# A MetaFormer block on one core: the loads of X chunks five steps later in SyncE's list

## The chip, the cores and the metric

The kernel runs on one core of a Trainium2 chip. The metric is device time in microseconds from start to end of one execution. Before the change the median of three runs is 4773.16 us (4766.62 to 4779.44). Each number with decimals in a row of the trace is a time in microseconds from the start of one profiled execution.

## The reference

The input x has 32 images of 256 channels and 64 x 64 pixels (4096 tokens), in float32. For each image:

```
x = x + conv(ln_c(x))
    conv(z): pooled = mean of z over the pixels
             delta  = 2 sigmoid(w2 relu(w1 pooled + b1) + b2) - 1    # per channel: alpha, beta of two branches
             max over the two branches of z * a + b
t = tokens of x                                                      # 4096 x 256
t = t + ffn(ln_t(t))
    ffn(z): weights = z wr + br                                      # one router logit per token
            the 2047 tokens with the largest weights are chosen
            for these: y = (gelu(z w1 + b1) w2 + b2) * weight        # 256 -> 1024 -> 256
            y scattered back to their places, + z
```

`ln_c` and `ln_t` normalize each token over its 256 channels.

## The kernel before, in words

The work is a software pipeline over images. A period of 32 steps (about 143 us when all stages run) carries four images at once: while PE does the FFN of image b, image b+1 gets its top-k and its gathered rows, image b+2 its convolution, image b+3 its first load. A step is one eighth of an FFN chunk: a first product (6 matmuls, L575), a gelu on ACT (L667), a second product two steps behind (8 matmuls, L590). An image has four FFN chunks of 512 chosen tokens.

All the other work is put between these steps by a list. `plan` (L32 to L84) gives every job a step on each engine that takes part in it, from the constants in `AT` (L27); an engine takes its jobs strictly in the order of the steps and waits at each one for its semaphores. Equal places go in the order of the calls of `put`: RL, LX, ..., DO, then LT. The steps aren't times: an engine that waits at one job holds all that stand behind it. The jobs, with k for the chunk of 512 tokens (0 to 7) or of 512 chosen rows (0 to 3):

- LT k (SP, L344): 512 KB of the image's tokens into one of three buffers T. N1 k (DVE, L769) takes their statistics, NORM (ACT, L629) normalizes them.
- LX k (SP, L384): 512 KB of the image by channels into X, which has room for four chunks (`X_RING`, L21). From the fifth chunk on, and for all chunks of later images, SP waits first until the router logits of the chunk that held the place are out (`s_logit`, L382).
- CV k: PE transposes a chunk of T (L454), ACT and DVE form the two branches (L646, L819), DVE adds the result to X (L825). Only this last addition waits for LX.
- N2 k: PE transposes X back to tokens (L454) and forms the router logits (L539), ACT copies the tokens to T (L620), DVE takes the statistics (L776).
- TK, RANK: the top-k on DVE with small matmuls, which ends in the index of each token in the table of chosen rows. ZS k (DVE, L794) scales the tokens; DO k (SP, L389) writes them to the output.
- SC k (POOL, L421): 32 indirect DMAs per image scatter the rows of T into `x_table` in DRAM.
- RL k (SP, L398): 520 KB of the table, 512 chosen rows, into `rows`, of which there are two. SP waits for y of chunk k-2 (`s_y`, L396), and for k = 0 also until all 32 scatters have landed (`s_scat`, L393).
- XN k (ACT, L653): four instructions that normalize the rows into `un`. XT k: PE transposes `un` (L454), ACT and DVE split it into two parts (L660, L902). The FFN of the chunk starts from these.
- y of a chunk (DVE, L915) follows its second products; FS k (POOL, L433) scatters it to the output with four indirect DMAs.

CV, N2 and XT share two PSUM banks in turn: a transpose waits until the job that used the bank before has been read out (L456).

On SP, one period's list before the change is (the place is the step within the period): LX0 2, RL1 3, LX1 4.5, DO0 5.5, LX2 and DO1 7, DO2 8.5, LX3 9.5, DO3 10, RL2 11, DO4 and LT0 11.5, LX4 12, DO5 13, LT1 13.5, LX5 and DO6 14.5, LT2 15.5, DO7 16, LX6 17, LT3 17.5, RL3 19, LX7 and LT4 19.5, LT5 21.5, LT6 23.5, LT7 25.5, RL0 28 (of the next image). PE has N2 k, which gives the logits of chunk k, at step 15.5 + 2.5 k (modulo 32), and DVE has CV k at 14.5 + 2.5 k; both belong to the image of the LX in the list. ACT has XN3 at 21.5 and XN0 at 29.5; PE has XT one step behind XN. POOL has FS1 at 18.5, and behind it the eight SC at 18.5 to 25.5.

Of the kernel before, what the change touches and what calls it, by code (L numbers as in the profile page):

```python
# [24 lines left out]


AT = dict(LT=-84.5, LTd=2, N1=-80, N1d=2, N1M=-64.5, NORM=-63, NORMd=1.1, SUM=-54, SE=-53.5,  # L27
          CV=-50, N2=-48.5, CVd=2.5, LX=-62, N2M=-29.5, TK=-27, TKd=1.4, ZS=-27.5, ZSd=1.5, RANK=-15.8,
          SC=-13.5, SCd=1.0)


def plan(chunks, fchunks, steps):  # L32
# [3 lines left out]
    def put(stage, k, **at):  # L36
        for engine, step in at.items():
            periods, slot = divmod(int(round(2 * step)), 2 * steps)
            slots[engine][slot].append((stage, -periods, k))
# [8 lines left out]
    for k in range(chunks):  # L48
        t = AT["CV"] + AT["CVd"] * k
        put("LX", k, SP=AT["LX"] + AT["CVd"] * k)  # L50
        put("CV", k, PE=t, ACT=t, DVE=t + 0.5)
    for k in range(chunks):
# [34 lines left out]
def bank_uses(plan_, steps, offsets):  # L87

    uses = []
    for slot in range(2 * steps):  # L90
        for job in plan_["PE"][slot]:
            if job[1] in offsets and job[0] in ("XT", "N2", "CV", "NORM"):
                uses += [job + (h,) for h in range(2)]
# [3 lines left out]
def metaformer_kernel(nc, x, x_tokens, conv_w1, conv_b1, conv_w2, conv_b2, router_w, router_b, ffn_w1, ffn_b1,  # L97
# [27 lines left out]
    with ctx:  # L125
# [319 lines left out]
        def _(pe):  # L445
# [10 lines left out]
            def bank_of(p, job, h):  # L456

                last = p.bank_before(job + (h,))
                if last is not None:
                    kind, off, k, i = last  # L460
                    b = p.b + off
                    if kind == "N2":
                        pe.wait_ge(s_copied, 2 * CHUNKS * b + 2 * k + i + 1)
                    elif kind == "CV":
                        pe.wait_ge(s_max, 2 * CHUNKS * b + 2 * k + i + 1)
# [12 lines left out]
            def stage(p, job):  # L478
# [31 lines left out]
                elif kind == "SE2":  # L510
# [5 lines left out]
                    m.then_inc(s_se, 1)  # L516
                elif kind == "CV":
                    for h in range(HALVES):
# [93 lines left out]
        def _(act):  # L612
            def stage(p, job):
# [22 lines left out]
                elif kind == "SE3":  # L636
                    act.wait_ge(s_pre, b + 1)
                    nc.scalar.activation(delta[:], pre[:], ACT.Tanh, scale=0.5).then_inc(s_delta, 1)
                elif kind == "CV":
                    if k == 0:  # L640
# [355 lines left out]
```

## Time and profile before

| | before |
|---|---|
| median of three runs | 4773.16 us |
| the profiled execution | 4769.39 us, span 4767.6 us |
| PE busy | 4401.7 us, 92% |
| DVE, ACT, POOL busy | 62%, 48%, 32% |
| mean granted clock of TensorE | 0.966 |
| DMA | 615.36 MB, 129 GB/s on average |
| loads of T, of X | 256 each, 512.0 KB, 6.0 and 4.4 us to landing (median) |
| loads of `rows` | 128, 520.0 KB, 3.8 us to landing (median) |

The busy times are shares of the span and don't say by themselves what sets the time: an engine is busy also where it doesn't matter, and PE, busy 92%, is idle in places that repeat. The chain of waits goes back from the last instruction, at each step to what released it. The views by stretch and by engine then show one period.

### The profile page before, as it was taken

How to read it: one execution, taken by the hardware profiler on the slowest of the kernel's cores; microseconds unless marked ns; L12 is line 12 of the kernel's file. 1: busy time of each engine (PE TensorE's matmuls, PEld its weight loads, DVE VectorE, ACT ScalarE, POOL GpSimd, SP SyncE). 2: the span in 40 equal slices, each digit the busy share in tenths (PEclk: the TensorE clock that was granted, in tenths of full speed). 3: DMA queues.
4: the chain of work that ended last, by engine and by line, in shares of the span. 5: the costliest groups of instructions: out<-in, count | busy, mean ns of one | idle time of the engine just before them, and what ended most of it. 6: DMA issues, size and time to landing. Idle time of an engine off the chain costs nothing.

```text
span 4767.6 us, 83820 instructions
## 1 busy us (share of the span) xinstructions
PE 4401.7 (92%) x27204; PEld 3665.8 (77%) x27204; DVE 2967.9 (62%) x8881; ACT 2286.7 (48%) x4162; POOL 1526.2 (32%) x1541
## 2 busy tenths in 40 slices
PE   3499999999999999999999999999999999999989
PEld 2378777778777778777777878778777778878877
DVE  4766666666666666666666666666666666666531
ACT  2355554445554445554455554445544445555422
POOL 0232233332233332233332243332233332233331
PEclk8699999999999999999999999999999999999999
DMA  4443343443343443343443343443343443343221
GB/s 134 138 131 128 119 147 121 142 145 128 116 147 123 145 144 129 119 148 123 141 145 129 119 146 128 136 145 127 118 146 125 142 145 129 119 147 129 95 89 36
DMA packets 436395, 615.36 MB, mean 129 GB/s; under 512 B 42704, under 2 KB 314770, under 8 KB 435884
## 3 DMA queue, kind: packets, MB, share of 16 engines
q1 hardware_dynamic: 362156, 473.69, 31.3%
q0 software_dynamic: 73728, 135.56, 7.8%
q8 instruction: 235, 3.85, 0.4%
q14 instruction: 276, 2.26, 0.2%
HBM read 339.41 MB, written 337.64 MB: 142 GB/s over the span
## 4 chain that ended last, share of the span: by engine, by line
PE 80%; DMA 8%; DVE 4%; issue 3%; ACT 3%; SPq 1%; POOL 1%; DVEq 0%; ACTq 0%; POOLq 0%
PE psum L590 32%; PE psum L575 28%; PE psum L454 12%; DMA rows<-x_table 4%; DMA T<-x_tokens 4%; PE psum L539 3%; PE psum L489 2%; PE psum L588 1%; ACT un L653 1%; POOL x_table L421 1%; DVE branch L819 1%; DVE X L825 1%; DVE stats L769 1%; PE psum L476 1%; PE psum L500 1%
## 5 line engine op out<-in xcount | busy, mean ns | idle before, releaser
L590 PE MATMUL psum<-w,g 128*128 128x256 f32 x8192 | 1975.2, 381 | 0.0
L590 PEld LDWEIGHTS psum<-w,g 128*128 128x128 f32 x8192 | 1530.2, 190 | 242.2 <-issue 17.9
L667 ACT ACTIVATE g<-psum,fb 128x512 f32<-128x512 f32 x1024 | 702.7, 686 | 1632.4 <-PE psum L575 1632.0
L433 POOL DMA_INDIRECT out<-y_out,row_id x512 | 500.7, 978 | 2683.5 <-DVE y_out L915 2556.9
L421 POOL DMA_INDIRECT x_table<-T,index x1024 | 1024.3, 1000 | 554.5 <-issue 554.5
L575 PE MATMUL psum<-xs_hi,w_hi 128*128 128x512 f32 x2048 | 965.1, 471 | 7.4 <-issue 7.4
L575 PE MATMUL psum<-xs_hi,w_lo 128*128 128x512 f32 x2048 | 822.7, 402 | 0.0
L575 PE MATMUL psum<-xs_lo,w_hi 128*128 128x512 f32 x2048 | 821.5, 401 | 0.0
L819 DVE SCALAR_TENSOR_TENSOR branch<-psum,coef,branch 128x512 f32<-128x512 f32 x512 | 362.7, 749 | 736.3 <-ACT branch L646 735.9
L629 ACT ACTIVATE T<-T,offset,rstd 128x256 f32<-128x256 f32 x1024 | 528.4, 592 | 0.0
L769 DVE BATCH_NORM_STATS2 stats<-T 128x6 f32<-128x256 f32 x1024 | 358.2, 412 | 211.6 <-DMA T<-x_tokens 211.0
L575 PEld LDWEIGHTS psum<-xs_hi,w_hi 128*128 128x128 f32 x2048 | 396.1, 193 | 102.4 <-issue 27.7
L575 PEld LDWEIGHTS psum<-xs_lo,w_hi 128*128 128x128 f32 x2048 | 393.3, 192 | 95.1
L646 ACT ACTIVATE branch<-psum,coef 128x512 f32<-128x512 f32 x512 | 369.7, 773 | 157.2 <-PE psum L454 155.7
L575 PEld LDWEIGHTS psum<-xs_hi,w_lo 128*128 128x128 f32 x2048 | 396.3, 193 | 60.2
L776 DVE BATCH_NORM_STATS2 stats<-T 128x6 f32<-128x256 f32 x1024 | 359.5, 412 | 122.8 <-ACT T L620 121.1
L454 PE MATMUL psum<-ident,X 128*128 128x128 f32 x2048 | 298.1, 291 | 125.1 <-DVE X L825 95.0
L620 ACT COPY T<-psum 128x512 f32<-128x512 f32 x512 | 279.5, 588 | 277.8 <-PE psum L454 276.5
L454 PEld LDWEIGHTS psum<-ident,X 128*128 128x128 f32 x2048 | 254.0, 150 | 183.3 <-DVE X L825 64.9
L825 DVE SCALAR_TENSOR_TENSOR X<-branch,coef,X 128x512 f32<-128x512 f32 x512 | 359.7, 744 | 0.0
L653 ACT ACTIVATE un<-rows 128x256 f32<-128x256 f32 x512 | 264.9, 591 | 190.3 <-DMA rows<-x_table 190.3
L794 DVE TENSOR_SCALAR T<-T,z_scale,z_offset 128x256 f32<-128x256 f32 x1024 | 352.2, 407 | 1.2
(117 smaller groups left out, 3445.7 us busy)
## 6 DMA issues: line engine op xcount, KB each, us to landing
T<-x_tokens SPq DMA_DIRECT2D x256, 512.0 KB, 6.0
X<-x SPq DMA_DIRECT2D x256, 512.0 KB, 4.4
out<-T SPq DMA_DIRECT2D x256, 512.0 KB, 3.6
rows<-x_table SPq DMA_DIRECT2D x128, 520.0 KB, 3.8
x_table<-T,index POOLq DMA_INDIRECT x1024
out<-y_out,row_id POOLq DMA_INDIRECT x512, 3.6
T<-ffn_w SPq DMA_DIRECT2D x1, 1024.0 KB, 5.4
w<-ffn_w SPq DMA_DIRECT2D x1, 1024.0 KB, 7.8
```

Source lines behind the costliest of these rows:

```text
L421: pool.indirect_dma_start(x_table[q], IndirectOffsetOnAxis(ap=index[:, j:j + 1], axis=0), T[q][:, j, :], None, bounds_check=CHOSEN - 1, oo ...
L433: pool.indirect_dma_start(out, IndirectOffsetOnAxis(ap=row_id[r][:, i:i + 1], axis=0), y_out[r][:, i, :], None, bounds_check=ROWS - 1, oob ...
L454: return nc.tensor.matmul(out, src, ident[:], is_transpose=True, skip_group_check=True, **flags)
L575: m = nc.tensor.matmul(bank[:], w[:, half, h * P:(h + 1) * P], v[f % 2][:, half, :], start=(n == 0), stop=(n == 5))
L590: m = nc.tensor.matmul(y_ps[half][:, (i % 2) * C:(i % 2 + 1) * C], g[r][:, tokens(i, P)], w2[:, h, :], start=False, stop=(h == HB - 1), sk ...
L629: a = nc.scalar.activation(row, row, ACT.Identity, bias=offset1[:, j:j + 1], scale=rstd[0][:, j:j + 1])
L646: nc.scalar.activation(branch[h][:], p.bank(job, h)[:], ACT.Identity, bias=coef[:, h, 3:4], scale=coef[:, h, 2:3]).then_inc(s_branch, 1)
L667: nc.scalar.activation(g[g_place(p.q, s)][:], bank[:], ACT.Gelu_apprx_tanh, bias=fb1[:, h:h + 1]).then_inc(s_g, 1)
L769: ins = nc.vector.bn_stats(stats[0][:, j, :], T[q][:, j, 0:C])
L776: ins = nc.vector.bn_stats(stats[1][:, j, :], T[q][:, j, 0:C])
L819: nc.vector.scalar_tensor_tensor(branch[h][:], p.bank(job, h)[:], coef[:, h, 0:1], branch[h][:], ALU.mult, ALU.max).then_inc(s_max, 1)
L825: nc.vector.scalar_tensor_tensor(at, branch[h][:], coef[:, h, 1:2], at, ALU.add, ALU.add).then_inc(s_x2, 1)
```

## The change

```diff
-          CV=-50, N2=-48.5, CVd=2.5, LX=-62, N2M=-29.5, TK=-27, TKd=1.4, ZS=-27.5, ZSd=1.5, RANK=-15.8,
+          CV=-50, N2=-48.5, CVd=2.5, LX=-57, N2M=-29.5, TK=-27, TKd=1.4, ZS=-27.5, ZSd=1.5, RANK=-15.8,
```

`put("LX", k, SP=AT["LX"] + AT["CVd"] * k)` (L50) is the only use of the constant. The places of LX0 to LX7 within the period become 7, 9.5, 12, 14.5, 17, 19.5, 22 and 24.5. No other job moves, and the conditions for which SP waits stay as they are:

```
elif kind == "LX":
    if later(b, 1) or k >= X_RING:
        sp.wait_ge(s_logit, CHUNKS * b + k - X_RING + 1)
        settled(sp)
    sp.dma_start(X[:, :, tokens(k % X_RING)], xT[b, :, :, tokens(k)]
                 ).then_inc(s_xin[k % X_RING], DMA)
```

## Rows read from the trace of the kernel before

**Rows 1.** The page: engine totals, and the chain that ended last by engine.

```profile
PE 4401.7 (92%) x27204; PEld 3665.8 (77%) x27204; DVE 2967.9 (62%) x8881; ACT 2286.7 (48%) x4162; POOL 1526.2 (32%) x1541
...
PE 80%; DMA 8%; DVE 4%; issue 3%; ACT 3%; SPq 1%; POOL 1%; DVEq 0%; ACTq 0%; POOLq 0%
```

**Rows 2.** Waits, 700 to 4400 us: us in total, times, longest.

```profile
DVE stats L769 <- DMA T<-x_tokens: 164.9, 51, 6.0
ACT un L653 <- DMA rows<-x_table: 142.7, 26, 6.0
...
PE psum L454 <- DVE branch L819: 105.6, 26, 4.6
PE psum L454 <- DVE X L825: 33.6, 26, 2.0
```

**Rows 3.** Timeline of SP: start, us, issue; LX6, RL3, LX7, LT4 to 7, RL0.

```profile
2184.24 0.37 SPq L384 DMA_DIRECT2D X<-x  x1
...
2185.44 0.47 SPq L398 DMA_DIRECT2D rows<-x_table  x1
2201.38 0.37 SPq L384 DMA_DIRECT2D X<-x  x1
2202.00 2.69 SPq L344 DMA_DIRECT2D T<-x_tokens  x4
2223.65 0.34 SPq L398 DMA_DIRECT2D rows<-x_table  x1
```

**Rows 4.** Timeline of ACT, the idle time before in brackets: XN3 and XN0.

```profile
2191.69 2.07 ACT L653 ACTIVATE un<-rows 128x256 f32<-128x256 f32 x4 [5.40 <-DMA rows<-x_table]
...
2229.45 2.07 ACT L653 ACTIVATE un<-rows 128x256 f32<-128x256 f32 x4
```

**Rows 5.** Timeline of PE: XT3 and XT0 of the same period.

```profile
2195.27 1.97 PE L454 MATMUL psum<-ident,un 128*128 128x128 f32 x8 [3.97 <-DVE branch L819]
...
2233.06 1.04 PE L454 MATMUL psum<-ident,un 128*128 128x128 f32 x8
```

**Rows 6.** Busy time by stretch: us, PE, PEld, DVE, ACT, POOL, clock, DMA, GB/s.

```profile
2195.00:2196.00 1.00, 0.73 (x4) 0.73 (x5) 1.00 (x3) 0.67 (x2) 0.69 (x2) 0.50 0.18 64
2210.00:2211.00 1.00, 0.16 (x1) 0.00 (x0) 1.00 (x3) 0.00 (x0) 0.83 (x1) 1.00 1.09 386
```

**Rows 7.** Timeline of DVE: y of chunk 1.

```profile
2170.93 1.66 DVE L915 SCALAR_TENSOR_TENSOR y_out<-psum,rows 128x256 f32<-128x256 f32 x4
```

**Rows 8.** Timeline of POOL: first issue of an FS1, FS1, FS3, the next FS1.

```profile
312.89 0.97 POOL L433 DMA_INDIRECT out<-y_out,row_id  x1 [32.10 <-DVE y_out L915]
...
2173.47 0.97 POOL L433 DMA_INDIRECT out<-y_out,row_id  x1 [32.19 <-DVE y_out L915]
...
2252.20 0.97 POOL L433 DMA_INDIRECT out<-y_out,row_id  x1 [25.01 <-DVE y_out L915]
...
2316.74 0.97 POOL L433 DMA_INDIRECT out<-y_out,row_id  x1 [32.19 <-DVE y_out L915]
```

**Rows 9.** Timeline of POOL, last images: FS1, FS3, and the last FS1 before scatters.

```profile
4460.36 0.97 POOL L433 DMA_INDIRECT out<-y_out,row_id  x1 [32.14 <-DVE y_out L915]
4534.17 0.97 POOL L433 DMA_INDIRECT out<-y_out,row_id  x1 [20.64 <-DVE y_out L915]
...
4588.57 0.97 POOL L433 DMA_INDIRECT out<-y_out,row_id  x1 [21.92 <-DVE y_out L915]
```

**Rows 10.** Timeline of ACT, last images: two XN0.

```profile
4513.58 2.08 ACT L653 ACTIVATE un<-rows 128x256 f32<-128x256 f32 x4 [0.86 <-DMA rows<-x_table]
...
4641.46 2.08 ACT L653 ACTIVATE un<-rows 128x256 f32<-128x256 f32 x4 [16.40 <-DMA rows<-x_table]
```

**Rows 11.** Timeline of PE, last images: XT3 and XT0.

```profile
4480.18 1.23 PE L454 MATMUL psum<-ident,un 128*128 128x128 f32 x8 [1.94 <-DVE branch L819]
...
4516.22 1.04 PE L454 MATMUL psum<-ident,un 128*128 128x128 f32 x8
```

**Rows 12.** Timeline of DVE in the head: an N1 of the second image.

```profile
103.50 1.40 DVE L769 BATCH_NORM_STATS2 stats<-T 128x6 f32<-128x256 f32 x4 [5.06 <-DMA T<-x_tokens]
```

## The prediction

> **What bounds the kernel now.** I read the engine totals first: PE is busy 92% of the span, and in the chain of waits it holds 80%, with DMA second at 8% [rows 1]. A kernel on one engine should have no DMA in its chain, so the next view is who waited for whom over 26 equal periods (one period is one image, 143 us) [rows 2]. Two DMA waits repeat in every period: ACT waits 142.7 us for a load of `rows`, DVE 164.9 us for loads of T. PE itself waits 105.6 us for CV's bank (L819) and 33.6 us for X (L825). Those are 4.1 and 1.3 us per period; the reader is to see that they have the two DMA waits behind them.
>
> The queue of SP in one period says why [rows 3]. At 2184.24 SP issues LX6. It had been held there until the router logits of chunk 2 were out, because X has four places and the new chunk takes the place of that one. RL3, the load of the fourth chunk of gathered rows, stands behind it and goes out at 2185.44. Its own condition (y of chunk 1, L915) had been met at 2170.93 + 1.66 = 2172.6 [rows 7]. So RL3 is 12.8 us late. ACT, which takes its instructions in order, then sits 5.40 us before XN3 [rows 4]; CV3's branch stands behind XN3 on ACT, and PE's transposes XT3 wait for the bank that this branch must free: 3.97 us idle before 2195.27 [rows 5]. When PE resumes, the granted clock is 0.50, the lower of its two levels (1.2 GHz) [rows 6]: XT3 takes 1.97 us where the same eight transposes take 1.04 us at 2233.06 [rows 5]. That is 0.9 us, and I estimate 0.5 us more for the products behind it: 1.4 us for the clock. The four loads LT4 to LT7 wait behind LX7 until 2202.00 in the same way [rows 3], which holds DVE's N1 and, through it, the 1.3 us for X. Sum per period: 4.0 + 1.4 + 1.3 = 6.7 us.
>
> A second chain runs beside this and is nearly as long. Call F the issue of the first of four POOL scatters of y chunk 1 (2173.47) [rows 8]. Behind them POOL issues 32 scatters into x_table, and only when all have landed may SP issue RL0, at 2223.65 [rows 3], F + 50.18. PE needs these rows for XT0, at 2233.06 [rows 5], F + 59.59. ACT starts XN0 at 2229.45 [rows 4], without a wait before it: the rows had just come.
>
> **The change part by part.** One number moves eight jobs per image in SP's list; ACT, DVE, PE and POOL keep theirs.
>
> *What LX is moved past.* By the list in the code, the order from the middle of a period becomes DO7, LX4, LT3, RL3, LX5, LT4, LT5, LX6, LT6, LX7, LT7, RL0. No job is added, so issue time and bytes are as before. LX4 to LX7 keep their condition (logits of chunk k-4) and are issued at about the same moments, since that condition and not the place in the list held them; LX0 to LX3, whose places had long been free, come later. X chunk k is read by DVE at step 14.5 + 2.5k, and LX k now stands 7.5 steps earlier (33 us of a period of 32 steps); its transfer takes 4.4 us by the page's list of issues, so this lateness costs nothing. If that cover were gone, DVE would wait at L825. The DOs, now not held behind LX4 and LX5, go out earlier; nothing waits for them before the next period.
>
> *RL3* goes out at its own condition, 2172.6 instead of 2185.4. Even at the 6.25 us from issue to XN3 of this period [rows 3, 4] the rows are there at 2178.9, before ACT gets to XN3 at 2191.69 - 5.40 = 2186.29. The wait goes, and PE's 4.0 us and the clock's 1.4 us with it. *LT4 to LT7* go out up to 28 us earlier; the T wait of DVE goes, and PE's 1.3 us.
>
> *What is late next.* With 6.7 us gone PE would come to XT0 at about F + 59.59 - 6.7 = F + 52.9. But its rows depend on POOL, whose order and condition are unchanged: F, 36 scatters, landing, RL0, landing, XN0. So the new bound is when XN0 can start. The end of the kernel shows that chain uncovered, twice. With X loads and CV still running but no T loads, ACT waited 0.86 us for the rows and began XN0 at 4513.58, which is 53.22 after F = 4460.36. With no loads at all it began at 4641.46, 52.89 after F = 4588.57 [rows 9, 10]. Upper bound: RL0 at F + 50.18 plus the 6.25 us that RL3 took in traffic, F + 56.4. I take F + 53.5, next to the 53.22, since the burst of LT4 to LT7 that fell on the last third of the scatters is gone. XN0's four instructions take 2.08 us [rows 10], so XT0 starts at F + 55.6, and PE idles some 2.7 us before it.
>
> The Trainium skill, page "DMA: Bandwidth & Descriptors", section "Issuing engines are not separate DMA queues", speaks against this: transfers from all issuing engines share the same 16 DMA engines and interleave, so loads moved ahead may slow the scatters. By the two ends of the kernel, 52.89 without loads and 53.22 with X loads, sharing costs 0.3 us [rows 9, 10]; what the rule in full would make of it is the second rival.
>
> *Price of the new stall in the clock.* The nearest row is the same end: PE waited only 1.94 us before XT3 and the transposes took 1.23 us [rows 11]. From where it stopped (4478.24) to XT0 at 4516.22 are 37.98 us; the undisturbed stretch is 52.9 - 17.83 = 35.1 us, by 2195.27 - 3.97 = F + 17.83 [rows 5]. So a stall of 1.94 us cost 2.9 in all, 1.0 of it clock. Bounds for the clock's part are 0.9 and 2; I take 1.5.
>
> **The sum.** From the first F (312.89) to that at 4460.36 are 29 periods [rows 8, 9], 143.02 us each. From the FS3 row at 2252.20 to the next F are 64.54 us [rows 8], all PE work that the change doesn't touch; so F to FS3 is 78.48 on average. From XT0 to FS3 are 19.14 us in the steady period (2233.06 to 2252.20) and 17.95 at the end (4516.22 to 4534.17) [rows 5, 8, 9, 11]; I take 18.3. After the change F to FS3 is 55.6 + 18.3 + 1.5 = 75.4. Gain 3.1 us per period, times 29, 89 us. Of 6.7 us removed, less than half arrives.
>
> In the head, while image 0 is prepared and PE has no FFN work, DVE waits 5.06 us for an LT behind an LX [rows 12]; I count 5 us. The later waits of the head are covered by the first scatter. In the last periods there are no LX, and the wait for RL0 is there already: nothing.
>
> Against the profiled execution's own 4769.4 us (span 4767.6): 4769.4 - 94 = 4675. The median of three runs lies 3.8 us above that execution, which adds to the forecast: 4677 with half of it kept.
>
> **Rivals.**
>
> *All 6.7 us arrive*, if the scatters finish earlier than at the ends: 29 x 6.7 + 5 = 199, 4570 us. For it: the burst at 2202 is gone. Against: with no loads whatever XN0 came at F + 52.89, so XT0 can't be before F + 55.0. Chance 0.06.
>
> *The scatter chain grows (slower).* LT4 and LT5 now leave at about F, with RL3 and LX5. If their bytes went ahead of the scatters, XN0 would move: three transfers of 0.5 MB at the 386 GB/s that full engines show [rows 6] are 4 us, XN0 at F + 57.5. It decides from F + 56.6, where F to FS3 is again 78.5; beyond it every microsecond costs 29 us. At F + 57.5 that is 26 us slower, 4795 to 4800. Against: DO6, LT2 and DO7, which followed LX5 so far, now leave before F, so the traffic there is the same, and RL0 was at F + 50.18 under it. In the skill's page the rule names no price; by its interleaving alone the trace agrees, with 0.3 us. Chance 0.04.
>
> *RL3 isn't freed*, because something else in the list holds SP past 2186 (LX4 waits for chunk 0's logits, DO7 for DVE's last ZS): then 4769 to 4775, no change. Against: the condition of LX4 stands five steps (22 us) ahead of that of LX6, which was met at 2184.24 [rows 3], so near 2162, and DVE's last ZS stands before it too. Chance 0.04.
>
> **How the numbers follow.** The forecast case has 0.86. Its own spread: XN0 at F + 52.9, 17.95 and 0.9 give 4.6 us per period and, with 10 us in the head, 4625; XN0 at F + 55.2 gives 1.4 and 4725. Some of the first rival and a little beyond the bounds are let in: 4612 to 4735. A measurement of this kernel can tell 0.3%, 14 us, from no change. Faster by more 0.92, within 0.04, slower 0.04.
>
> **What would show it.** Right: SP issues RL3 within a microsecond of the second y of chunk 1, ahead of LX5; XN3 and N1 have no DMA wait; XN0 has one, of about 4 us, in every period; PE's longest steady wait stands before XT0, for `un`, with the clock at its lower level behind it; F to F is 139.9. Wrong: no wait before XN0 and F to F near 136 (first rival); RL0 later than F + 53 (second); XN3 still waiting (third).

## The result and the profile after

The changed kernel takes 4715.53 us (median of four runs, 4711.8 to 4722.9), beside 4776.3 us for the kernel before (median of four, with one more run than in the table of the time before). The ratio is 0.9877, with a 95% interval of 0.9857 to 0.9898: 1.2% faster. The forecast was 4677 us, with a range of 4612 to 4735. Of the 94 us that the sum gave, 54 arrived: the profiled execution took 4715.71 us (span 4713.9) against 4769.39 us.

The page of the changed kernel, engine totals and the chain that ended last, by engine and by line:

```profile
PE 4404.9 (93%) x27204; PEld 3669.2 (78%) x27204; DVE 2981.2 (63%) x8881; ACT 2287.5 (49%) x4162; POOL 1528.6 (32%) x1541
...
PE 53%; POOL 18%; issue 16%; DMA 5%; DVE 4%; ACT 3%; POOLq 1%; SPq 0%; ACTq 0%; DVEq 0%
PE psum L590 22%; PE psum L575 18%; POOL x_table L421 17%; PE psum L454 6%; DMA rows<-x_table 3%; PE psum L489 2%; DMA x_table<-T,index 2%; PE psum L539 1%; ACT un L653 1%; DVE y_out L915 1%; DVE X L825 1%; POOL out L433 1%; PE psum L588 1%; ACT branch L646 1%; PE psum L500 1%
```

The busy times are those of before [rows 1]; the chain is another. PE fell in it from 80% to 53%, and the 32 scatters of POOL (L421), with the time between their issues, are now in it. An engine that is busy 32% of the span now stands in the chain of waits, and the rows below show where.

The waits of the changed kernel, 700 to 4400 us, against [rows 2]:

```profile
ACT un L653 <- DMA rows<-x_table: 137.6, 26, 6.2
...
PE psum L454 <- ACT un L653: 99.8, 26, 4.8
```

By the total, ACT's wait for `rows` looks unchanged (142.7 before), but it is another job. The queue of SP, ACT and PE in one period show it. SP first (F is 4121.62 here), against [rows 3]:

```profile
4120.84 0.34 SPq L398 DMA_DIRECT2D rows<-x_table  x1
4121.51 0.37 SPq L384 DMA_DIRECT2D X<-x  x1
4122.13 2.01 SPq L344 DMA_DIRECT2D T<-x_tokens  x2
4132.40 0.37 SPq L384 DMA_DIRECT2D X<-x  x1
4133.04 0.37 SPq L344 DMA_DIRECT2D T<-x_tokens  x1
4144.37 0.38 SPq L384 DMA_DIRECT2D X<-x  x1
4145.01 0.37 SPq L344 DMA_DIRECT2D T<-x_tokens  x1
4171.74 25.93 SPq L398 DMA_DIRECT2D rows<-x_table  x2
```

DVE's y of chunk 1, which is RL3's own condition, against [rows 7]:

```profile
4119.08 1.66 DVE L915 SCALAR_TENSOR_TENSOR y_out<-psum,rows 128x256 f32<-128x256 f32 x4
```

RL3 goes out 0.1 us after this y (4119.08 + 1.66 = 4120.74), before F and ahead of LX5; LT4 and LT5 follow at once. RL0 goes out at F + 50.12, as before (F + 50.18). ACT's XN3 and XN0 of this period, against [rows 4]:

```profile
4134.34 2.06 ACT L653 ACTIVATE un<-rows 128x256 f32<-128x256 f32 x4
4175.88 2.07 ACT L653 ACTIVATE un<-rows 128x256 f32<-128x256 f32 x4 [5.36 <-DMA rows<-x_table]
```

And PE's XT3 and XT0, against [rows 5]:

```profile
4139.29 1.04 PE L454 MATMUL psum<-ident,un 128*128 128x128 f32 x8
4178.09 1.97 PE L454 MATMUL psum<-ident,un 128*128 128x128 f32 x8 [3.90 <-ACT un L653]
```

The stall moved from XT3 to XT0, nearly whole: 3.97 us before, 3.90 us now. Behind it the clock is at its lower level, as it was behind the old one [rows 6]. Busy time by stretch, with the clock in the third column from the end:

```profile
4174.00:4175.00 1.00, 0.18 (x1) 0.00 (x0) 0.00 (x0) 0.00 (x0) 0.69 (x2) 1.00 0.88 352
...
4178.00:4179.00 1.00, 0.92 (x5) 0.92 (x6) 0.00 (x0) 0.53 (x1) 0.00 (x0) 0.50 0.00 0
...
4182.00:4183.00 1.00, 1.00 (x13) 0.97 (x15) 0.63 (x2) 0.73 (x2) 0.00 (x0) 0.50 0.00 0
```

The POOL timeline gives the period, against [rows 8]: the first F; F, the first of the 32 scatters behind it, FS3 and the next F of this period; and the F that ends the 29 periods.

```profile
308.51 0.97 POOL L433 DMA_INDIRECT out<-y_out,row_id  x1 [32.10 <-DVE y_out L915]
...
4121.62 0.97 POOL L433 DMA_INDIRECT out<-y_out,row_id  x1 [32.20 <-DVE y_out L915]
...
4126.73 0.99 POOL L421 DMA_INDIRECT x_table<-T,index  x1 [0.30 <-issue]
...
4198.11 0.97 POOL L433 DMA_INDIRECT out<-y_out,row_id  x1 [22.74 <-DVE y_out L915]
...
4262.67 0.97 POOL L433 DMA_INDIRECT out<-y_out,row_id  x1 [32.19 <-DVE y_out L915]
...
4404.98 0.97 POOL L433 DMA_INDIRECT out<-y_out,row_id  x1 [32.13 <-DVE y_out L915]
```

(4404.98 - 308.51) / 29 = 141.26 us, 1.76 less than before: 51.0 us. The first F comes 4.4 us earlier, and from the last of these F to the end are 308.9 instead of 307.2 us. 51.0 + 4.4 - 1.7 = 53.7, the difference of the spans.

### The profile page after: what moved, and what is told of

Its sections match the earlier page's. It is cut to its first block, busy times and chain, and to the rows that moved or that the text cites. A ratio compares the mean times of both kernels' runs of the same rounds, so it can differ in the third digit from the quotient of the medians.

```text
span 4713.9 us, 83820 instructions
## 1 busy us (share of the span) xinstructions
PE 4404.9 (93%) x27204; PEld 3669.2 (78%) x27204; DVE 2981.2 (63%) x8881; ACT 2287.5 (49%) x4162; POOL 1528.6 (32%) x1541
## 4 chain that ended last, share of the span: by engine, by line
PE 53%; POOL 18%; issue 16%; DMA 5%; DVE 4%; ACT 3%; POOLq 1%; SPq 0%; ACTq 0%; DVEq 0%
PE psum L590 22%; PE psum L575 18%; POOL x_table L421 17%; PE psum L454 6%; DMA rows<-x_table 3%; PE psum L489 2%; DMA x_table<-T,index 2%; PE psum L539 1%; ACT un L653 1%; DVE y_out L915 1%; DVE X L825 1%; POOL out L433 1%; PE psum L588 1%; ACT branch L646 1%; PE psum L500 1%
## 5 line engine op out<-in xcount | busy, mean ns | idle before, releaser
L421 POOL DMA_INDIRECT x_table<-T,index x1024 | 1022.2, 998 | 550.3 <-issue 550.3
L902 DVE TENSOR_TENSOR xs_lo<-psum,xs_hi 128x512 fp32r<-128x512 f32 x256 | 166.1, 683 | 364.4 <-ACT xs_hi L660 364.4
L454 PE MATMUL psum<-ident,X 128*128 128x128 f32 x2048 | 311.2, 300 | 69.5 <-DVE X L825 45.6
```

The costliest lines, as they stand in the source:

```text
L421: pool.indirect_dma_start(x_table[q], IndirectOffsetOnAxis(ap=index[:, j:j + 1], axis=0), T[q][:, j, :], None, bounds_check=CHOSEN - 1, oo ...
L454: return nc.tensor.matmul(out, src, ident[:], is_transpose=True, skip_group_check=True, **flags)
```

## The experiments

All times are medians. The ratio is to runs of the kernel before that were taken beside each kernel (their medians are 4771.7 to 4777.7 us). "F to XN0" and "F to FS3" are means over the same 29 periods, read from the timelines; with FS1 late, F no longer stands ahead of the scatters, so they are left empty. PE's idle time is that of the waits, 700 to 4400 us.

| kernel | us | ratio to before (95%) | F to XN0 | F to FS3 | PE idle before XT3, XT0 (us per period) |
|---|---|---|---|---|---|
| before | 4773.16 | | 56.56 | 78.46 | 4.1, 0 |
| changed (-57) | 4715.53 | 0.9877 (0.9857 to 0.9898) | 54.13 | 76.70 | 0, 3.8 |
| changed, FS1 late | 4538.08 | 0.9515 (0.9497 to 0.9533) | | | 0, 0 |
| before, FS1 late | 4765.30 | 0.9982 (0.9972 to 0.9991) | | | 4.1, 0 |
| -60 | 4715.55 | 0.9881 (0.9864 to 0.9899) | 54.05 | 76.63 | 0, 3.7 |
| -60.5 | 4661.54 | 0.9767 (0.9750 to 0.9783) | 54.05 | 74.92 | 2.3, 0.1 |
| RL3 alone | 4692.15 | 0.9834 (0.9813 to 0.9855) | 53.86 | 75.70 | 0, 1.9 |
| LT3 alone | 4730.72 | 0.9906 (0.9882 to 0.9930) | 55.49 | 77.09 | 2.9, 0 |
| LT4 alone | 4723.50 | 0.9892 (0.9875 to 0.9908) | 55.71 | 77.07 | 4.3, 0 |
| changed, 24 transposes | 4681.65 | 0.9804 (0.9788 to 0.9820) | 54.35 | 75.57 | 0, 1.4 |
| changed, 36 transposes | 4688.66 | 0.9826 (0.9810 to 0.9842) | 54.83 | 75.60 | 0, 0.8 |

**Is POOL's order the new bound?** FS1 is put behind the 32 scatters into `x_table`, once in the changed kernel and once in the kernel before.

```diff
-        put("FS", f, POOL=t + hb + 2.5)
+        put("FS", f, POOL=t + hb + (10 if f == 1 else 2.5))
```

In the changed kernel:

> The changed kernel, with FS1 (the four scatters of y chunk 1) moved behind the 32 scatters into x_table on POOL. Theory (scatter chain): POOL's order now sets when RL0 can go; without the four scatters ahead it goes 5.1 us earlier, the wait of ACT before XN0 (5.25 us a period) nearly ends, PE is not idle before XT0, the clock stays up: F to FS3 falls from 76.7 to about 71.2, 29 x 5.5 = 160 us, about 4555 us. Rival (the rest is lost to contention of the DMA engines, not to POOL's order): rows for XN0 land as late as now, 4705 to 4720 us. Second rival (only the wait goes, the clock's loss stays): about 4610 us.

In the kernel before:

> The kernel before, with FS1 moved behind the 32 scatters on POOL and nothing else. Theory: there XN0 did not wait for its rows (2 us of slack on ACT), so rows that come 5.1 us earlier move nothing: 4765 to 4780 us, no change. Rival (the order on POOL is worth its 5 us a period by itself): 4620 to 4650 us.

The first gave 4538 us, 17 below the theory's 4555 and far from both rivals. Its waits, 700 to 4400 us:

```profile
ACT un L653 <- DMA rows<-x_table: 33.7, 27, 2.2
...
PE psum L454 <- ACT un L653: 0.7, 1, 0.7
```

ACT still waits 1.3 us per period for the rows, but PE no longer does. The same edit in the kernel before left PE's wait as it was:

```profile
ACT un L653 <- DMA rows<-x_table: 143.0, 26, 6.0
...
PE psum L454 <- DVE branch L819: 105.9, 26, 4.5
```

It gained 0.2%, within what was called no change. In the profiled executions all of it lies at the end: the third XN0 from the last starts at the same moment as before (4374.31 for 4374.28), the last one waited 12.54 instead of 16.40 us and starts 3.9 us earlier, and the span is 3.5 us shorter. So the five microseconds of four scatters (4121.62 to 4126.73) are worth 177 us in one kernel and 6 to 8 in the other: the order on POOL became the bound only when SP's order stopped being it. The version with both edits is the best that ran.

**Is it the order or the time?** LX at -60 and at -60.5, half a step apart: at -60.5 RL3 stands behind LX6, at -60 before it. In both LT4 stands before LX7.

```diff
-          ..., LX=-62, ...
+          ..., LX=-60.5, ...        # the other kernel: LX=-60
```

> The kernel before with LX at -60, half a step later than at -60.5: RL3 now stands before LX6, LT4 before LX7, nothing else of the list that is waited for differs from the change at -57. Theory (it is the order, not the time): the whole gain of the change is there, 4708 to 4722 us. Rival (the five steps matter as a distance in time between the loads): about two fifths of it, 4745 to 4755 us.

> The kernel before with LX at -60.5: in SP's list LT4 comes before LX7, but RL3 still stands behind LX6. Theory: the wait of DVE for T goes (1.3 us of PE's wait for X per period), the wait before XN3 stays as it is; PE still comes to XT0 later than the rows, so all of it arrives: 29 x 1.3 = 38 us, about 4735 us. Rival (parts give their share of the 61 us that the whole change gave): 12 us, about 4762 us. Rival (any spreading of the loads does it): 4712 us.

At -60 the whole result of -57 is there. That the medians agree to 0.02 us is luck: the runs of either kernel spread over 11 to 12 us. At -60.5 all three expectations failed: it is 54 us faster than the change. SP at -60.5 (F is 2124.79):

```profile
2135.57 0.37 SPq L384 DMA_DIRECT2D X<-x  x1
2136.14 0.34 SPq L398 DMA_DIRECT2D rows<-x_table  x1
2136.73 0.37 SPq L344 DMA_DIRECT2D T<-x_tokens  x1
```

ACT's XN3 and XN0, and PE's XT3 and XT0:

```profile
2141.23 2.08 ACT L653 ACTIVATE un<-rows 128x256 f32<-128x256 f32 x4 [3.61 <-DMA rows<-x_table]
2179.53 2.08 ACT L653 ACTIVATE un<-rows 128x256 f32<-128x256 f32 x4 [2.13 <-DMA rows<-x_table]
```

```profile
2144.81 1.32 PE L454 MATMUL psum<-ident,un 128*128 128x128 f32 x8 [2.18 <-DVE branch L819]
...
2181.73 1.09 PE L454 MATMUL psum<-ident,un 128*128 128x128 f32 x8 [0.68 <-ACT un L653]
```

I had overlooked that LT3 also changes places with LX6, so that no load of T goes out between LX6 and RL3. In the kernel before, one stood between the first two lines of [rows 3]:

```profile
2184.87 0.37 SPq L344 DMA_DIRECT2D T<-x_tokens  x1
```

At -60.5 RL3 goes out 0.6 us earlier behind LX6, and its rows reach ACT in 5.1 us instead of 6.25. XT3 waits 2.2 us and not 4, and in this period the clock does not fall behind it:

```profile
2145.00:2146.00 1.00, 0.99 (x9) 0.75 (x9) 1.00 (x3) 0.71 (x2) 0.69 (x2) 1.00 0.20 68
```

In others it does. Here are XT3 and the clock of another period at -60.5:

```profile
1304.10 1.97 PE L454 MATMUL psum<-ident,un 128*128 128x128 f32 x8 [2.58 <-DVE branch L819]
```

```profile
1305.00:1306.00 1.00, 1.00 (x6) 1.00 (x6) 1.00 (x3) 0.58 (x1) 0.69 (x2) 0.50 0.11 39
```

Of 24 periods between 780 and 4200 us, the clock fell behind XT3 in 13 at -60.5 and in all 24 in the kernel before.

XN0 starts at the same F + 54.05 as in the changed kernel, which is the scatter chain again. But PE comes to XT0 later, by the 2.3 us that it had waited before XT3, is idle before XT0 for 0.1 us instead of 3.8, and FS3 follows XN0 after 20.87 us instead of 22.57. What PE loses at XT3, stall and clock, is over before the rows for XT0 are there, and cost nothing. A stall right before XT0 costs the clock in the stretch that the next period waits for: there the clock fell in all 24 periods of the changed kernel and in none at -60.5.

**What does each part do alone?** Each kernel is that of before with one job moved.

```diff
-        put("RL", f, SP=t - 4 if f == 0 else t - 5)
+        put("RL", f, SP=t - 4 if f == 0 else t - 7.5 if f == 3 else t - 5)     # RL3 alone
...
-        put("LT", k, SP=AT["LT"] + AT["LTd"] * k)
+        put("LT", k, SP=AT["LT"] + AT["LTd"] * k - (1 if k == 3 else 0))       # LT3 alone
+        put("LT", k, SP=AT["LT"] + AT["LTd"] * k - (0.5 if k == 4 else 0))     # LT4 alone
```

> The kernel before (LX at -62) with RL3 alone moved, to 16.5, before LX6. The wait before XN3 goes; the T wait stays, which costs PE 1.3 us. Theory (scatter chain, and the clock falls only behind the longer stalls): XN0 starts at F + 54 as with the change, PE is idle before XT0 for about 2 us instead of 4, the clock mostly stays up: F to FS3 75 to 76, 4665 to 4700 us, no slower than the whole change. Rival (the two parts add up): less than the change, 4725 us. Rival (the clock has no part): 4714 us.

> The kernel before with LT3 alone moved one step earlier, to 16.5, before LX6, so that no load of T goes out between LX6 and RL3. RL3 goes out as late as before. Theory from the run at -60.5: its rows land 1.6 us earlier because one load less is ahead of them; PE's stall before XT3 falls from 4.1 to 2.3 us and the clock stays up behind it (1.4 us): 29 x 3.2 = 93 us, about 4680 us. Rival (what helped at -60.5 was LT4 ahead of LX7): no change, 4765 to 4775 us.

> The kernel before with LT4 alone moved half a step earlier, to 19, between RL3 and LX7. Theory: the T wait goes, PE's 1.3 us before N2 4 with it, the stall before XT3 stays: 29 x 1.3 = 38 us, about 4735 us. Rival (LT4 slows the rows of RL3, which leave just before it): 4765 us or slower. Rival (it is the part that made -60.5 fast): 4670 us.

RL3 alone is 23 us faster than the change that contains it: with the T wait left in, PE reaches XT0 later and is idle there for 50.4 us in the stretch instead of 99.8. The scatter chain sets XN0 either way; what is gained is the clock, which fell there in 14 of the 24 periods and not in all: XN0 to FS3 takes 21.84 us instead of 22.57, and XN0 starts 0.3 us earlier. RL3 and LT4 alone gain 1.7% and 1.1%, the change, which does both, 1.2%. They don't add up, because the scatter chain stands behind them.

LT4 alone gained some 52 us where 38 were expected. The profiled executions are 46 us apart: 40 in the 29 periods (PE's wait for X is gone as forecast), and 5.4 from the first F, the head's part, which I had left out of that expectation. LT3 alone missed, with 4731 for 4680. Its waits:

```profile
PE psum L454 <- DVE branch L819: 74.4, 26, 4.2
PE psum L454 <- DVE xs_lo L902: 38.5, 39, 1.2
PE psum L454 <- DVE X L825: 36.4, 26, 2.1
```

The stall before XT3 fell only to 2.9 us, the clock still fell behind it in 15 of the 24 periods, and the next transposes wait 0.5 us more for `xs_lo` than before (25.1 there). From RL3 to XN3 are 5.8 us here on average, between 6.3 in the kernel before and 5.2 at -60.5. So LT3 between the two loads explains only about half of what -60.5 gained there; where the other half comes from is open.

**Does the stall cost the clock as well?** PE gets useless work to do before it waits for XT0: 24 or 36 transposes of the identity, into columns that nothing reads.

```diff
                 elif kind == "XT":
+                    for _ in range(24 if k == 0 and p.full else 0):          # the other kernel: 36
+                        flip_block(count_ps[:, 320:448], ident[:], start=True, stop=True)
                     pe.wait_ge(s_un, FCHUNKS * b + k + 1)
```

> The changed kernel with 24 more transposes of the identity (2.6 us of PE, to columns that nothing reads) before PE waits for XT0 in every full period. Theory (the stall before XT0 also costs the clock, some 1.7 us a period behind it): PE's idle time falls to about 1.2 us, the clock stays up, F to FS3 falls from 76.7 to about 75, 4660 to 4680 us, though there is more work. Rival (the clock has no part, or 1.2 us are enough for it to fall): no change or slower, 4710 to 4730 us.

> The changed kernel with 36 instead of 24 transposes of the identity before XT0 (4.2 us of PE, about as long as PE is idle there). Theory: with 24 the clock still fell in some periods, behind the 1.4 us that were left and the 1.0 us wait for xs_lo; with the gap filled it stays up in nearly all, and the whole price of the clock shows: as at -60.5, where XN0 starts at the same F + 54 and PE is not idle before XT0, FS3 follows at F + 75.0: about 4665 us. Rival (24 took all that the clock had): 4680 us or, where the fill makes PE late, more.

With 24, the kernel does 2.8 us more work per period and is 34 us faster than the changed kernel. PE of one period (XT0 is the second line, N2 the third):

```profile
2175.83 2.78 PE L454 MATMUL psum<-ident 128*128 128x128 f32 x24
2180.83 1.09 PE L454 MATMUL psum<-ident,un 128*128 128x128 f32 x8 [2.22 <-ACT un L655]
2182.89 1.97 PE L454 MATMUL psum<-ident,X 128*128 128x128 f32 x8 [0.96 <-DVE xs_lo L904]
```

XT0 is at full clock here, and N2, 0.96 us of idle time later, is not. The clock fell behind XT0 in 9 of the 24 periods; in the changed kernel it did in all, and with 36 transposes in 2. Over all it is 0.978 with 24 instead of 0.964. With 36, XN0 to FS3 is 20.77 us, the same as at -60.5 (20.87) and 1.8 less than in the changed kernel (22.57). That is the clock's price, found in two ways; the changed kernel with FS1 late, where PE is not idle before XT0 either, gives 20.86. But the time, 4689 for an expected 4665, missed: XN0 itself starts 0.7 us later (F + 54.83), since RL0 does (F + 50.60 for 50.01). Why the scatters finish later beside these transposes is open.

## Why the prediction was right, and where it fell short

The mechanism was the one forecast, and its signs are in the profile: RL3 ahead of LX5 and before F, no DMA wait at XN3, none at N1 in the steady part, a DMA wait at XN0 in every period, PE's longest steady wait before XT0 for `un`, the clock down behind it. RL0 at F + 50.0 and FS3 to F at 64.56 (4198.11 to 4262.67; 64.54 forecast) came as forecast. Two signs missed in size: the wait at XN0 is 5.3 us and not about 4, and F to F is 141.26 us and not 139.9. The first rival (all 6.7 us arrive) failed as argued: 1.76 us per period arrived. The third failed with RL3 at 4120.84. The second, a longer scatter chain, failed in its main point, RL0; its direction shows in the rows behind RL0, by less than a microsecond.

That the time lies in the range is owed to the range's width: 1.76 us per period is near the low end of the spread (1.4), and 3.1 were forecast. What was off is the size of the terms, together 1.3 us per period, 29 x 1.3 = 38 us of the 40 that are missing:

- "I take F + 53.5" for XN0: it is F + 54.1 (RL0 at 50.01, XN0 4.1 us later), 0.6 us more. I had taken the value from a period at the end of the kernel, where RL0 goes out at F + 49.52 (first view below), half a microsecond earlier than in the steady part, and the rows take 3.7 us. The steady period of the same trace had the better value: there RL0 takes 4.1 us to landing (second view below), F + 50.18 + 4.1 = F + 54.3, and XN0 started 1.7 us behind that, so the rows had not "just come". Why the scatters and the rows land later in the steady part no run isolates.
- "I take 18.3" from XT0 to FS3, without the clock: 18.5 in the two kernels whose clock mostly stays up there (-60.5 and 36 transposes), 0.2 more. From XN0 to XT0 are 2.2 us (4175.88 to 4178.09) and not 2.08, 0.1 more.
- "Bounds for the clock's part are 0.9 and 2; I take 1.5": XT0 to FS3 takes 20.4 us in the changed kernel, 1.9 more than these 18.5 (1.8 from XN0), so 0.4 above what I took. PE is idle for 3.8 us and not the 2.7 of the sum. The price was read from a stall of 1.9 us.

```profile
4509.88 0.33 SPq L398 DMA_DIRECT2D rows<-x_table  x1
```

```profile
rows<-x_table SPq DMA_DIRECT2D x1, 520.0 KB, 4.1
```


The last term is also the one whose meaning I had missed: I booked it as a surcharge on the wait, where it is the reason that a smaller move of the same loads (-60.5) or half of the change (RL3 alone) does better than the whole.

The head gave 4.4 us of the 5 forecast. The end lost 1.7 us where nothing was forecast.

## What to carry to other kernels

In a queue that is issued in order, a load that must wait long belongs behind the loads that need not. What counts is which load stands before which: moved by two steps (-60) the loads of X gave all that five steps gave, LT4 put ahead of LX7 by half a step gave 1.1%, and a place in a list says nothing about time. Before a stall is removed, measure the next chain from its source to its consumer (here POOL's first scatter to XT0); what it leaves is the gain, and shortening it afterwards can be worth three times the first edit. Where a chain behind sets the end, look at where PE's idle time falls: 2.3 us ahead of XT3, which the chain covers, cost nothing here, and 3.8 us right before XT0 cost 1.8 us of clock per period.

## What the runs showed of the hardware

More PE work made the kernel faster: 24 useless transposes per period, 34 us less. After stalls of 3.7 to 4.5 us before XT3 in the kernel before, the granted clock fell to 0.50 in all of 24 periods; after 2.0 to 2.7 us at -60.5 it did in 13 of 24, so a stall half as long can be enough and need not be. And 520 KB of gathered rows reached ACT after 6.3 us on average where they went out 1.2 us behind a load of X, with a load of T between the two. Without that load of T, and 0.6 us behind the load of X, it was 5.8 us in one kernel (LT3 alone) and 5.2 in another (-60.5).
